# Graph attention pass: which engine makes the messages of steps 8 to 11 of each chunk

## The diff under test

POOL makes the messages of steps 8 to 11 in a product of its own, ahead of its gather at offset 5 of the chunk, and those of steps 12 to 15 ahead of its gather at offset 8, as before. DVE makes four pairs (steps 0 to 7). The waits on `s_msg` and `s_pool_msg` follow.

```diff
-        V_OPS, LOADS, SET_OPS, PAIRS_DVE = 7, 11, 4, (CH - QU) // 2
+        V_OPS, LOADS, SET_OPS, DVE_STEPS = 7, 11, 4, 8
@@ gpsimd
-            def last_messages(b):
+            def messages(b, u, steps):
-                k = b * quarters + quarters - 1
+                k = b * quarters + u // QU
                 pool.wait_ge(landed[k % groups], (k // groups + 1) * (16 * QU))
-                pool.wait_ge(s_msg, (b + 1) * PAIRS_DVE)
+                pool.wait_ge(s_msg, (b + 1) * DVE_STEPS // 2)
                 pool.wait_ge(s_agg, (k - 1) * QU)
...
             for step in range(count * CH + RING1):
+                if step >= RING1 and (step - RING1) % CH == CH // 4 + 1:
+                    messages((step - RING1) // CH, DVE_STEPS, CH - QU - DVE_STEPS)
                 if step >= RING1 and (step - RING1) % CH == CH // 2:
-                    last_messages((step - RING1) // CH)
+                    messages((step - RING1) // CH, CH - QU, QU)
@@ tensor, add_up
-                    if u == CH - QU:
-                        pe.wait_ge(s_pool_msg, b + 1)
-                    elif u % 2 == 0 and u < CH - QU:
-                        pe.wait_ge(s_msg, b * PAIRS_DVE + u // 2 + 1)
+                    if u == DVE_STEPS:
+                        pe.wait_ge(s_pool_msg, b * 2 + 1)
+                    elif u == CH - QU:
+                        pe.wait_ge(s_pool_msg, b * 2 + 2)
+                    elif u % 2 == 0 and u < DVE_STEPS:
+                        pe.wait_ge(s_msg, (b * DVE_STEPS + u) // 2 + 1)
@@ scalar, weights_of
-                    act.wait_ge(s_msg, (a - 1) * PAIRS_DVE)
-                    act.wait_ge(s_pool_msg, a - 1)
+                    act.wait_ge(s_msg, (a - 1) * DVE_STEPS // 2)
+                    act.wait_ge(s_pool_msg, (a - 1) * 2)
@@ vector, turn
                 of(a, backward)
-                of(b, messages, 4)
                 of(b, add, at, 5)
                 of(a, minus_max)
                 of(c, dot, 1)
                 of(b, add, at, 6)
-                of(b, messages, 5)
                 of(a, shrink_of)
                 of(c, product, 4)
```

More of the change, by code:

```diff
@@ L401, in _ @@
         def _(pool):
-            def last_messages(b):
-                k = b * quarters + quarters - 1
+            def messages(b, u, steps):
+                k = b * quarters + u // QU
                 pool.wait_ge(landed[k % groups], (k // groups + 1) * (16 * QU))
-                pool.wait_ge(s_msg, (b + 1) * PAIRS_DVE)
+                pool.wait_ge(s_msg, (b + 1) * DVE_STEPS // 2)
                 pool.wait_ge(s_agg, (k - 1) * QU)
[L408 to L412, removed]
+                first = (b * CH + u) % RING1
+                nc.gpsimd.tensor_tensor(msg[:, u // QU % 2, u % QU:u % QU + steps].rearrange("p u (h c) -> p u h c", c=HC)[:, :, :, 0:HD],
+                                        ring[:, first:first + steps, D:2 * D].rearrange("p u (h d) -> p u h d", h=H),
+                                        prob[:, b % 2].rearrange("p h u -> p u h")[:, u:u + steps, :].unsqueeze(3)
+                                        .to_broadcast([P, steps, H, HD]), ALU.mult).then_inc(s_pool_msg, 1)
             for step in range(count * CH + RING1):
+                if step >= RING1 and (step - RING1) % CH == CH // 4 + 1:
+                    messages((step - RING1) // CH, DVE_STEPS, CH - QU - DVE_STEPS)
                 if step >= RING1 and (step - RING1) % CH == CH // 2:
-                    last_messages((step - RING1) // CH)
+                    messages((step - RING1) // CH, CH - QU, QU)
                 if step >= count * CH:
```

## What the kernel has to compute

```python
score = jnp.einsum('ehd,ehd->eh', K[src], Q[dst]) / np.sqrt(HD) + edge_bias
m = jax.ops.segment_max(score, dst, num_segments=n)
ex = jnp.exp(score - m[dst])
denom = jax.ops.segment_sum(ex, dst, num_segments=n)
attn = ex / denom[dst]
out = jax.ops.segment_sum(attn[:, :, None] * V[src], dst, num_segments=n)
```

## Where the time went without the edit

| What | Value |
|---|---|
| Median of 3 runs | 5073.83 us |
| Profiled execution, its own time | 5066.17 us |
| Span of that execution in the trace | 5064.4 us |
| Span's DVE, TensorE matmul, POOL, ACT busy | 60%, 77%, 48%, 37% |
| Window 1000 to 1200 us (inside the pass): DVE busy | 181.91 us |
| same window: TensorE matmul busy | 153.40 us |
| same window: POOL busy | 136.09 us |
| same window: ACT busy | 86.44 us |
| same window: mean granted TensorE clock | 0.93 |

### One profiled run, no edit

The page is one execution under the profiler, slowest core; times in us unless marked ns, Lnnn a source line. Parts: engine busy times, 40 slices in busy tenths (PEclk is TensorE's granted clock), DMA queues, the critical chain, the costliest instruction groups (busy, mean ns, idle before and its releaser), DMA issues. The chain is left out here.

```text
span 5064.4 us, 69867 instructions
## 1 busy us (share of the span) xinstructions
PE 3884.9 (77%) x16154; PEld 2803.7 (55%) x16282; DVE 3050.9 (60%) x7623; ACT 1867.1 (37%) x5097; POOL 2436.4 (48%) x2442
## 2 busy tenths in 40 slices
PE   6977777777777679948865777777774349999998
PEld 3555555555555458837743444444443347777776
DVE  3389989898998756660145777777777761111111
ACT  1434444444444213302224555555553303333332
POOL 2166666666666420001146777777773403333332
PEclk8989999999999889978976777777786579999999
DMA  2565655555665232211174444444443441111111
GB/s 76 180 182 168 169 164 167 163 168 164 169 170 161 68 100 92 93 38 47 55 210 113 111 111 111 111 110 110 110 109 87 130 145 30 32 31 31 31 31 27
DMA packets 316121, 553.59 MB, mean 109 GB/s; under 512 B 63430, under 2 KB 213782, under 8 KB 315856
## 3 DMA queue, kind: packets, MB, share of 16 engines
q0 software_dynamic: 137120, 388.63, 29.1%
q1 hardware_dynamic: 178736, 161.98, 10.4%
HBM read 459.75 MB, written 90.62 MB: 109 GB/s over the span
## 5 line engine op out<-in xcount | busy, mean ns | idle before, releaser
L427 POOL DMA_INDIRECT attend_ring<-kv_rows,all_step_src x880 | 852.6, 969 | 457.5 <-PE attend_ps_agg L468 232.8
L931 POOL DMA_INDIRECT edge_ring<-head_rows,all_step_src x880 | 861.7, 979 | 284.8 <-issue 180.1
L967 PE MATMUL edge_ps_agg<-edge_msg,edge_sel 128*128 128x264 f32 x1760 | 647.3, 494 | 204.0 <-DVE graph_acc L1266 103.1
L468 PE MATMUL attend_ps_agg<-attend_msg,attend_sel 128*128 128x264 f32 x1760 | 574.0, 426 | 185.8 <-DVE graph_qa L785 142.4
L2816 DVE TENSOR_TENSOR moe_gl<-moe_ps_h,moe_act 128x341 f32<-128x341 f32 x210 | 107.9, 514 | 776.3 <-PE moe_ps_h L2734 776.3
L967 PEld LDWEIGHTS edge_ps_agg<-edge_msg,edge_sel 128*128 128x128 f32 x1760 | 378.0, 239 | 342.8 <-issue 154.9
L452 PE MATMUL attend_ps_q<-graph_qa,attend_sel_t 128*128 x1760 | 513.2, 420 | 4.2 <-DVE attend_prod L680 3.8
L468 PEld LDWEIGHTS attend_ps_agg<-attend_msg,attend_sel 128*128 128x128 f32 x1760 | 315.6, 199 | 339.2 <-DVE graph_qa L785 190.4
L2734 PE MATMUL moe_ps_h<-experts_w,moe_xt 128*128 x1680 | 501.3, 451 | 0.6 <-ACT moe_xt L2765 0.6
L785 DVE SCALAR_TENSOR_TENSOR graph_qa<-graph_qa,all_step_same,attend_ps_agg 128x264 f32 x880 | 422.0, 480 | 68.8 <-PE attend_ps_agg L468 37.3
L2688 POOL DMA_INDIRECT out<-moe_y,moe_to_row x105 | 166.7, 1587 | 580.1 <-ACT moe_y L2774 565.1
(11 more groups left out here) (424 smaller groups left out, 6437.2 us busy)
## 6 DMA issues: line engine op xcount, KB each, us to landing
attend_ring<-kv_rows,all_step_src POOLq DMA_INDIRECT x880
edge_ring<-head_rows,all_step_src POOLq DMA_INDIRECT x880
kv_rows<-qkv_kv SPq DMA_DIRECT2D x25, 512.0 KB, 2.9
experts_w<-in_w_t SPq DMA_DIRECT2D x16, 682.0 KB
attend_mask<-run_starts SPq DMA_DIRECT2D x440, 8.1 KB
edge_mask<-run_starts SPq DMA_DIRECT2D x440, 8.1 KB
head_rows<-hds_hh SPq DMA_DIRECT2D x25, 264.0 KB, 3.3
qkv_x<-in_x SPq DMA_DIRECT2D x25, 256.0 KB, 3.2
```

Source lines behind the costliest of these rows:

```text
L427: nc.gpsimd.indirect_dma_start(ring[:, step % RING1, :], None, g.kv_rows, bass.IndirectOffsetOnAxis(g.step_src[:, step:step + 1], 0)).then ...
L468: nc.tensor.matmul(ps_agg[i % SUM_BANKS][:, 0:AGG], sel[:, q % 2, u % QU, :], msg[:, q % 2, u % QU, :], start=True, stop=True).then_inc(s_ ...
L931: nc.gpsimd.indirect_dma_start(ring[:, n % slots, u, :], None, g.head_rows, bass.IndirectOffsetOnAxis(g.step_src[:, step:step + 1], 0)).th ...
L967: nc.tensor.matmul(ps_agg[i % BANKS][:, 0:AGG], sel[:, q % 2, u % QU, :], msg[:, q % 2, u % QU, :], start=True, stop=True).then_inc(s_agg, 1)
```

## A guess before measuring

DVE was taken to bound the first graph's pass, with TensorE answering last in stretches. Saving 0.88 us a chunk, 48 us, less 5 us for late POOL, gave 43 us saved: 5031 us, range 4996 to 5062.

## Measured

Run time went up by 1.4%.

The changed kernel takes 5143.66 us (median of 6 runs, 5136.22 to 5151.53) against 5073.76 us before: ratio 1.0138, 95% interval 1.0125 to 1.0151. It is 70 us slower where 43 us less were forecast. The profiled execution took 5142.96 us. (DVE is the vector engine, POOL is GpSimd, ACT the scalar engine; SBUF and PSUM are the two memories of a core that the tiles lie in.)

The account below looks back on a forecast made before the run.

Parts of the forecast that it names:

- POOL gains a second product, which it has the idle time for.: POOL, in each chunk of the first graph's pass: one more product of 1.98 us, fitting in POOL's idle time.
- the first removed pair: DVE message pair at 1024.76 with DVE work packed around it; what follows can move up by its 0.68 us.
- DVE loses 1.35 us a chunk, of which 0.88 count.: DVE, first graph's pass: two message pairs of 0.675 us removed per chunk; 0.88 us counts, 48 us over 55 chunks.
- The second: Removed DVE message pair between two accumulations; TensorE would hold DVE there, so only about 0.2 us counts.
- POOL's chain just fits; 0.1 us a chunk for late ones.: POOL's two products and three gathers end about 0.2 us before the sum of step 12; late chunks cost 5 us.
- The strongest way to the other side is POOL's chain, which exposes one whole product: 5109 us.: Sums wait for POOL's gathers and products: 0.63 us more in each of 55 chunks, 35 us; slower by over 0.2%: 0.06.

## Afterwards

### Why the prediction was wrong

**The cause.** The change made the kernel 70 us slower because POOL's new product lies over a DVE instruction that cannot run beside it. The backward scan, one of the steps on DVE that turn scores into weights, reads both its inputs from SBUF, and while the product runs the scan waits for its end: 2.01 us instead of 0.47 in 52 of the 55 chunks, 80 us. With the scan's input moved to PSUM, and both products where the change put them, the scan took 0.47 us inside the product and the kernel 5059.38 us, 84 us less; the same move in the kernel before, where no product overlaps the scan, changed its time by 0.1%, within its interval. With the product added to the kernel before and its result read by nobody, the scan took 2.09 us and the kernel 162 us more. In that kernel two message pairs of DVE, also with both inputs in SBUF, happened to lie over a product and took 1.50 and 2.16 us instead of 0.68. No run changed what POOL's product reads, so that its reading of SBUF is what holds the scan is not shown.

The page "SBUF — State Buffer" of the Trainium skill, in the section "SBUF: two separate sides", says that VectorE and GpSimd (DVE and POOL) share a pair of SBUF ports as an exclusive lock, held for a whole instruction, and that a VectorE instruction with two SBUF inputs needs it against a GpSimd instruction that reads SBUF. The trace agrees: 0.47 us for the scan with one input in PSUM against 2.01 us with both in SBUF, during the same product. The section gives the ports to whichever instruction starts first. In this trace 15 scans recorded as starting 0.04 to 0.09 us ahead of the product took 2.31 to 2.35 us all the same, so at that distance the measurement decides otherwise, or the recorded starts are not the ones that count.

**"POOL gains a second product, which it has the idle time for."** This is the step that failed. POOL had the time, and its product took 1.98 us as forecast. But the step charged the product to POOL alone and put its cost to DVE at nothing, where it was 1.54 us in each of 52 chunks. The prediction asked when the product would end and not which DVE instructions lay under it: in the trace of before, the first removed pair started at 1024.76 us, right behind the backward scan, and the product was forecast to start at 1024.43 us, inside that scan:

```profile
1024.37 0.47 DVE L743 TENSOR_TENSOR_SCAN attend_most<-attend_mask,attend_carry,attend_fwd 128x128 f32<-128x128 f32 x1
```

**"DVE loses 1.35 us a chunk, of which 0.88 count."** The direction was right and the size too large. With the pairs removed and no new product the kernel took 5035.43 us, 34 us less than the kernel before beside it (5069.91 us), and chunks at full clock were 0.61 us shorter. The first removed pair counted nearly whole, 0.60 us of the 0.68 forecast. The second, forecast at 0.2, gave nothing: TensorE needs 3.34 us from the transpose of the weights to the point where DVE can add step 8, with or without that pair.

**"POOL's chain just fits; 0.1 us a chunk for late ones."** The chain was the right one and its cost was too small. With the scan's wait removed by its input in PSUM, POOL's second product ended only 0.25 us before the sum of step 12 started, that sum had waited 1.09 us, and the chunk at full clock was 24.51 us against 23.99 without the new product: 0.5 us a chunk. Of the gain of 34 us some 10 were left then (ratio 0.9979).

**"The strongest way to the other side is POOL's chain, which exposes one whole product: 5109 us."** The time did end on that side, by another way. POOL's chain was there, but at 0.5 us a chunk it took gain away and would not have made the kernel slower.

**What the prediction did not have.** The scan's wait left TensorE idle for 2.49 us, and in 15 of 40 chunks the granted clock then fell to half, which cost 1.69 us in each; in the other 25 it had fallen earlier in the chunk. In the kernel before, with 0.8 to 1.75 us idle at this place, none of 41 chunks has a fall there. With eight filler matmuls in that wait, scan and products as they were, the clock fell behind it in no chunk, the mean clock went from 0.92 to 0.95 and the time from 5143.66 to 5106.79 us. So a chunk of the changed kernel is 1.56 us longer between 500 and 1600 us (27.30 against 25.74): 1.34 to 1.56 for the scan's wait, less 0.61 for the pairs, and the rest, about 0.6 to 0.8, falls of the clock, most of them in the stretch behind the wait.

### What to carry to other kernels

Before work is moved to POOL, list the DVE instructions that will run in the same microseconds and where their inputs lie: here those with both tensor inputs in SBUF waited for the end of POOL's product (its gathers held none of them), and the wait is booked as busy time of an instruction that the diff doesn't touch. So compare the mean length of every group before and after, and look for a length near that of the POOL product. One input in PSUM was enough to end it here, and a shift in time may only hand the wait to the next instruction: with the product one gather later the scan was back at 0.47 us, but a small instruction behind it waited and the time was 5079.89 us.

### What the runs showed that was not expected

- An instruction of eight elements on one partition, with one tensor input in SBUF, was held by the product as well: its mean went from 0.152 to 1.057 us once the product lay over it. The page "Advanced Engine Details and Errata" of the Trainium skill, section "GPSIMD Details", names the two-port modes of VectorE beside two SBUF inputs as what conflicts with GpSimd. The 1.057 us fit that, but no run changed this instruction's mode.
- The reduction of 128 x 1024 elements from SBUF, with one input too, was not held: 1.21 us inside a product and 1.20 outside, in the changed kernel.
- The product itself never gave way: 1.964 to 1.992 us in all 110 of the changed kernel.
- An idle wait of TensorE of 2.49 us was followed by half the clock for some 3.4 us, behind work that had kept it busy at full clock before. In the chunks where the clock had been at half earlier, a wait of the same length was not followed by a fall.
